# An attention and quantised FFN block: operands transposed on the host, LayerNorm folded into the projection, split queries turned by DMA

### What is the reference?

```python
def layer(x, ctx):                       # x, ctx: (8, 128, 256)
    x = x + xattn(layernorm(x), ctx)
    return x + ffn(layernorm(x))

def xattn(X, enc):                       # 32 query heads, 8 key/value groups, head size 8
    q = X @ Wq.T + bq; k = enc @ Wk.T + bk; v = enc @ Wv.T + bv
    scores = einsum('bgrqd,bgkd->bgrqk', q, k) / sqrt(8)
    scores = where(causal | padding, -inf, scores)
    return (softmax(scores) @ v) @ Wo.T + bo

def ffn(x):
    h = silu(bit_linear(x, w_gate)) * bit_linear(x, w_up)
    return bit_linear(rms_norm(h, ln_weight), w_down)

def bit_linear(x, w):
    # x: round(x * 127 / max|x| of its row), scaled back
    # w: clip(round(w / mean|w|), -1, 1), scaled back
    return einsum('bsh,oh->bso', quant_x(x), quant_w(w))
```

### Which lines change?

The host now hands over x and ctx turned (beside x as it is), all weights turned, one vector of biases, the causal mask in both orientations and the padding in both; the output projection's rows are permuted to suit. TensorE's transposes of x, ctx, of all weights and of the mask are gone, and with them ScalarE's copies of them from PSUM. LayerNorm is folded: the mean is taken out of the columns of Wq once, the projection takes raw x, and the factor rs1 is applied when VectorE reads the result. The split queries no longer pass through TensorE and ScalarE: SyncE issues a DMA transpose of q_st (128 x 1024 fp16) straight into QA. The loads of the FFN weights move from SyncE's queue to ScalarE's, whose program has no wait ahead of them. Rounding of the FFN weights moves from GpSimd to ScalarE and clipping from VectorE to GpSimd; the rounded activations are transposed as fp16 codes and decoded in the copy out of PSUM; the maxima are transposed in fp32 without a copy first.

```diff
@@ SyncE
 sp.dma_start(X[:, 0, :], x[0, :, :]).then_inc(in_x0, 16)
-sp.dma_start(C[:, 0, :], ctx_in[0, :, :]).then_inc(in_c0, 16)
...
+sp.dma_start(XT[:, 0, :, :], xT[:, 0, :, :]).then_inc(in_xt0, 16)
+sp.dma_start(bias_bc[:, :], biases.partition_broadcast(P)).then_inc(in_bias, 16)
...
 sp.dma_start(X[:, 2:B, :], x[2:B, :, :].rearrange("b p h -> p b h")).then_inc(in_x, 16)
+sp.dma_start(XT[:, 2:B, :, :], xT[:, 2:B, :, :]).then_inc(in_xt, 16)
+sp.dma_start(CT[:, 2:B, :, :], cT[:, 2:B, :, :]).then_inc(in_ct, 16)
+sp.dma_start(woT[:, :, :], woT_in).then_inc(in_wo, 16)
+def turn_q(f):
+    sp.wait_ge(q_split, 2 * f + 2)
+    if f >= NBUF:
+        sp.wait_ge(exp_full, 8 * (f - NBUF) + 8)
+    sp.dma_start_transpose(QA[:, f % NBUF, :, :], q_st[:, f % 2, :, :, :].rearrange("p n j s -> p (n j s)")).then_inc(q_land, 16)
+turn_q(0)
+turn_q(1)
 for b in range(B):
     sp.wait_ge(b_free, b_use("m", b) + 1)
     sp.dma_start(QA[MROW:P:Q, b % NBUF, :, :], mT[:, b % 2, :]).then_inc(m_land[b % 2], 16)
+    if b + 2 < B:
+        turn_q(b + 2)
@@ GpSimd
 def split_q(f, h):
     if f >= 2:
-        pool.wait_ge(a_full, a_use("qt", f - 2) + 1)
+        pool.wait_ge(q_land, 16 * (f - 1))
...
-def round_w(n):
...
+def clip_w(n):
+    pool.wait_ge(w_round, n + 1)
+    g.tensor_scalar(wraw(n), wraw(n), ROUND - 1.0, ROUND + 1.0, ALU.max, ALU.min).then_inc(w_clip, 1)
+    pool.wait_ge(w_clip, n + 1)
+    g.tensor_scalar(wquant(n), wraw(n), 1.0, -ROUND, ALU.mult, ALU.add).then_inc(w_quant, 1)
@@ ScalarE
-def evac_xc(f):
-def evac_q(f):
-def evac_wT(n):
...
+def round_w(n):
+    act.wait_ge(wsc_ready, 1)
+    a.activation(wraw(n), wraw(n), ACT.Copy, scale=wscale[:, n // 2:n // 2 + 1], bias=ROUND).then_inc(w_round, 1)
...
 for t, i in HEAD:
     step(t, i)
+    if (t, i) == (-1, 6):
+        act.dma_start(wg_raw[:, :], wgT_in).then_inc(in_ffn[0], 16)
+        act.dma_start(wu_raw[:, :], wuT_in).then_inc(in_ffn[1], 16)
+        act.dma_start(wd_raw[:, :], wdT_in).then_inc(in_ffn[2], 16)
+        act.dma_start(lnw_bc[:, :], lnw.partition_broadcast(P)).then_inc(in_lnw, 16)
@@ VectorE
-def norm1(f):
...
+def centre_wq():
+    v.scalar_tensor_tensor(wqT[:, :, :], ps_max[:, 0, 0:H].unsqueeze(1).to_broadcast([P, KB, H]), -1.0 / H,
+                           wq_in[:, :, :], ALU.mult, ALU.add).then_inc(wq_ready, 1)
 def evac_proj(f):
...
-    v.tensor_tensor(qf[:, f % 2, :], bank[:, 0:H], bq_bc[:, :], ALU.add).then_inc(free, 1)
+    v.scalar_tensor_tensor(qf[:, f % 2, :], ps_a[:, 0:H], rs1[:, f:f + 1], bias_bc[:, 0:H],
+                           ALU.mult, ALU.add).then_inc(a_free, 1)
 def quant_x(b):
...
-    after(v.tensor_scalar(xy[:, b % 2, :], y, rsx[:, b:b + 1], ROUND, ALU.mult, ALU.add))
-    v.tensor_scalar(xq[:, b, :], xy[:, b % 2, :], ROUND, None, ALU.subtract).then_inc(xq_ready, 1)
+    v.tensor_scalar(xy[:, b % 2, :], y, rsx[:, b:b + 1], ROUND + CODE, ALU.mult, ALU.add).then_inc(xy_ready, 1)
@@ TensorE
-def xc_T(f):
-def q_T(f):
-def ternary_T(m):
 def project(f):
...
+        last = mm(ps_a[:, 0:H], XT[:, f, k, :], wqT[:, k, :], start=(k == 0), stop=(k == KB - 1))
 def max_scores(n):
     if pl == 0:
-        pe.wait_ge(a_free, a_use("qt", b) + 1)
+        pe.wait_ge(q_land, 16 * (b + 1))
...
 def h_T(n):
-    last = T.transpose(ps_pv[:, i // (IB // 2), col:col + P], hy[:, n % 2, P * i:P * i + P], id_f[:, :])
+    last = T.transpose(ps_pv[:, n % 2, :].bitcast(F16)[:, P * i:P * i + P],
+                       codes(hy[:, n % 2, P * i:P * i + P]), id_h[:, :])
```

More of the change, by code:

```diff
@@ L38 @@
 MSCALE = 256.0
+CODE = 16896.0
 ROUND = 12582912.0
+STEP, ZERO = 512.0, -1536.0
 LN_EPS, RMS_EPS, QEPS = 1e-5, 1e-6, 1e-5
@@ L212, in xattn_ffn @@
         out_done = sem("out_done")
-        SLOTS = range(-2, B + 4)
-        b_use = {("xc", 1): 0, ("kt", 0): 1, ("proj", 1): 2, ("kt", 1): 3}
+        SLOTS = range(-1, B + 4)
+        A_AT, B_AT = {}, {}
         for t in SLOTS:
-            for kind, b in (("m", t - 1), ("at", t - 3), ("o", t - 3), ("n", t - 2)):
+            for i, kind, b in ((0, "proj", t + 1), (3, "xq", t - 4), (4, "kt", t + 1)):
                 if 0 <= b < B:
-                    b_use[kind, b] = len(b_use)
-        A_AT = {(-2, 1): ("xc", 0), (-2, 3): ("proj", 0), (-1, 3): ("qt", 0),
-                (0, 1): ("xc", 2), (0, 3): ("proj", 2), (0, 5): ("qt", 1)}
@@ L228, in xattn_ffn @@
[L228 to L231, removed]
+                    A_AT[t, i] = (kind, b)
+            for i, kind, b in ((0, "m", t - 1), (2, "at", t - 3), (5, "o", t - 3), (7, "n", t - 2)):
+                if 0 <= b < B:
+                    B_AT[t, i] = (kind, b)
@@ L232, in xattn_ffn, with b_use @@
         a_uses = {use: n for n, (_, use) in enumerate(sorted(A_AT.items()))}
-        FRONT_AT = {**A_AT, **B_AT}
+        b_uses = {use: n for n, (_, use) in enumerate(sorted(B_AT.items()))}
         def a_use(kind, f):
             return a_uses[kind, f]
[L238 to L241, removed]
+        def b_use(kind, f):
+            return b_uses[kind, f]
@@ L244, in xattn_ffn @@
         WP = 1024
[L245 to L257, removed]
+        NWP = 6
+        W_ROUND = {(t, i): n for n, (t, i) in enumerate(((2, 3), (2, 7), (3, 3), (3, 7), (4, 3), (4, 7)))}
@@ L261, in xattn_ffn, with wraw, wquant @@
+        W_CLIP = {(t, i): n for n, (t, i) in enumerate(((2, 5), (3, 1), (3, 5), (4, 1), (4, 5), (5, 1)))}
+        ABS_STEP = {(0, 5): 0, (0, 7): 1, (1, 1): 2}
+        WSUM_SLOT = 2
+        def wraw(n):
+            k, c = divmod(n, 2)
+            return (wg_raw, wu_raw, wd_raw)[k][:, WP * c:WP * c + WP]
+        def wquant(n):
+            k, c = divmod(n, 2)
+            return (wgT, wuT, wdT)[k][:, :, :].rearrange("p a b -> p (a b)")[:, WP * c:WP * c + WP]
         STEPS = [(t, i) for t in SLOTS for i in range(8)]
@@ L264, in xattn_ffn @@
         CUTS = [LAST_EXP, (B + 2, 2), (B + 2, 5), (B + 2, 7), STEPS[-1]]
-        QUANT_STEP = {(b + 4, 1) if b != B - 2 else (B + 1, 7): b for b in range(B)}
-        XQ_STEP = {(B, 6): 0, (B + 1, 0): 1}
+        QUANT_STEP = {(b + 4, 1): b for b in range(B)}
         PERIODS = range(B + 4)
@@ L404, in step @@
-                if i == 3 and 1 <= f < B:
-                    split_q(f, 0)
-                    split_q(f, 1)
-                if i == 4 and t == 0:
-                    key_mask()
-                if i == 3 and 0 <= t - 1 < B:
-                    residual_bias(t - 1)
-                if i == 3 and t == -1:
-                    norm1_scale(2)
-                for n in range(NWP):
-                    if i == 5 and w_slot(n) == t:
-                        round_w(n)
-                    if i == 5 and w_slot(n) == t - 1:
-                        ternary_w(n)
+                if i == 0 and 0 <= t + 1 < B:
+                    split_k(t + 1)
@@ L418, in step @@
+                if i == 1 and 1 <= t + 1 < B:
+                    split_q(t + 1, 0)
+                    split_q(t + 1, 1)
+                if i == 2 and 0 <= t - 3 < B:
+                    residual_bias(t - 3)
+                if i == 2 and 0 <= t + 2 < B:
+                    norm1_scale(t + 2)
+                if i == 5 and t == -1:
+                    key_mask()
+                if (t, i) in W_CLIP:
+                    clip_w(W_CLIP[t, i])
                 if i == 5 and 0 <= t - 3 < B:
@@ L692, in evac_k @@
             def evac_k(f):
-                bank, full, free, uses = front("kt", f)
-                dve.wait_ge(full, uses + 1)
+                dve.wait_ge(a_full, a_use("kt", f) + 1)
                 if f >= NBUF:
@@ L699, in evac_k, with max_bank, weight_scales, normalise @@
                     last = v.tensor_copy(KZ[rows, f % NBUF, :, j, :],
-                                         bank[rows, :].bitcast(F16)[:, 0:NHH * P].rearrange("p (a k) -> p a k", a=NHH))
-                last.then_inc(free, 1)
+                                         a_h[rows, 0:NHH * P].rearrange("p (a k) -> p a k", a=NHH))
+                last.then_inc(a_free, 1)
+            def max_bank(n):
+                b, pl = n // 8, n % 8
+                dve.wait_ge(max_full, n + 1)
+                if n % 8 == 0 and b >= 2:
+                    dve.wait_ge(b_full, b_use("m", b - 2) + 1)
+                v.reduce_max(mx[:, b % 2, :, pl], ps_max[:, n % 2, :].rearrange("p (j k) -> p j k", j=NJ), AX_X).then_inc(max_read, 1)
+            def weight_scales():
+                dve.wait_ge(b_full, b_use("m", WSUM_SLOT - 1) + 1)
+                after(v.tensor_scalar(wmean[:, :], ps_b[:, 256:259], 1.0 / (I * H), QEPS, ALU.mult, ALU.max))
+                v.reciprocal(wscale[:, :], wmean[:, :]).then_inc(wsc_ready, 1)
+            def normalise(b):
+                dve.wait_ge(b_full, b_use("n", b) + 1)
+                src = ps_b[:, :].rearrange("p (n c) -> p n c", c=2 * HD)
+                after(v.reciprocal(rden[:, :], src[:, :, HD]))
+                v.tensor_tensor(at[:, b % 2, :].rearrange("p (n d) -> p n d", d=HD), src[:, :, 0:HD],
```

(167 more changed lines are left out.)

445 lines of the change are left out of this document (133 added, 312 removed).

### Where does the old version spend its time?

How to read it: one execution, slowest core, us unless ns; L and a number is a source line. 1 busy time by engine, 2 the same in 40 slices (tenths; PEclk the granted TensorE clock), 3 DMA queues, 4 the chain that set the end, 5 groups by cost and what they waited for, 6 DMA issues and landing times.

```text
span 177.5 us, 2905 instructions
## 1 busy us (share of the span) xinstructions
PE 152.6 (86%) x926; PEld 83.6 (47%) x929; DVE 136.9 (77%) x341; ACT 101.8 (57%) x176; POOL 90.7 (51%) x177
## 2 busy tenths in 40 slices
PE   4786888999999999999997999989857595898572
PEld 0565525445455555564534455444434154475451
DVE  1697897965985988989979985936389979889922
ACT  2312668743763563564563476367775779599750
POOL 3652835429449518792491600401054896889710
PEclk9999999999999999999999999999999879699999
DMA  5789970000000000000000000000000000010011
GB/s 170 110 277 349 357 296 4 0 4 0 4 2 2 0 6 0 0 2 2 4 2 0 0 6 0 0 2 6 0 0 0 0 2 0 21 44 30 30 59 59
DMA packets 7678, 8.19 MB, mean 46 GB/s; under 512 B 1136, under 2 KB 7280, under 8 KB 7664
## 3 DMA queue, kind: packets, MB, share of 16 engines
q1 hardware_dynamic: 7232, 7.62, 13.8%
q10 hardware_dynamic: 432, 0.39, 0.7%
HBM read 6.90 MB, written 1.05 MB: 45 GB/s over the span
## 4 chain that ended last, share of the span: by engine, by line
PE 57%; DVE 22%; ACT 7%; issue 6%; POOL 5%; DMA 2%; DVEq 0%; POOLq 0%; ACTq 0%
PE ps_pv L966 8%; PE ps_max L939 7%; PE ps_exp L952 7%; PE ps_exp L953 6%; PE ps_max L940 6%; PE ps_b L926 4%; DVE wg_raw L787 3%; PE ps_max L1072 3%; PE ps_a L876 2%; PE ps_exp L1074 2%; DVE xn L714 2%; DVE xn L629 2%; DVE hmx L794 2%; DMA X<-in_x 2%; PE ps_b L1094 2%
## 5 line engine op out<-in xcount | busy, mean ns | idle before, releaser
L497 ACT ACTIVATE PT<-ps_exp 128x512 f32<-128x512 f32 x64 | 37.9, 595 | 27.8 <-PE ps_exp L953 27.8
L663 DVE TENSOR_REDUCE mx<-ps_max 128x4 f32<-128x512 f32 x64 | 43.0, 686 | 11.0 <-PE ps_max L940 10.4
L939 PE MATMUL ps_max<-mask_q,id_b 128*128 128x512 bf16 x64 | 24.5, 383 | 1.7 <-DVE mx L663 1.7
L952 PE MATMUL ps_exp<-mask_k,id_b 128*128 128x512 bf16 x64 | 24.3, 380 | 0.1
L953 PE MATMUL ps_exp<-QA,KZ 128*128 128x512 f16 x64 | 24.3, 379 | 0.0
L940 PE MATMUL ps_max<-KZ,QA 128*128 128x512 f16 x64 | 24.3, 379 | 0.0
L378 POOL TENSOR_SCALAR var<-mv 128x1 f32<-128x1 f32 x8 | 1.8, 223 | 35.7 <-DVE mv L709 35.7
L444 POOL TENSOR_TENSOR wu_raw<-wg_raw,lnw_bc 128x1024 f32<-128x1024 f32 (+1 forms) x8 | 17.8, 2223 | 2.8 <-DVE wg_raw L787 2.8
L966 PE MATMUL ps_pv<-PT,V 128*32 128x512 f32 x128 | 17.0, 605 | 0.5 <-ACT PT L497 0.5
L1072 PE MATMUL ps_max<-wgT,xqT 128*128 128x512 bf16 x29 | 10.6, 445 | 5.9 <-DVE wg_raw L787 5.7
L939 PEld LDWEIGHTS ps_max<-mask_q,id_b 128*128 128x128 bf16 x64 | 6.3, 98 | 15.8 <-issue 6.3
(11 more groups left out here) (168 smaller groups left out, 343.3 us busy)
## 6 DMA issues: line engine op xcount, KB each, us to landing
wg_raw<-in_L_ffn_w_gate SPq DMA_DIRECT2D x1, 1024.0 KB, 10.2
wu_raw<-in_L_ffn_w_up SPq DMA_DIRECT2D x1, 1024.0 KB, 11.7
wd_raw<-in_L_ffn_w_down SPq DMA_DIRECT2D x1, 1024.0 KB, 11.4
out<-Y SPq DMA_DIRECT2D x8, 128.0 KB, 1.7
X<-in_x SPq DMA_DIRECT2D x1, 768.0 KB, 8.4
C<-in_ctx SPq DMA_DIRECT2D x1, 768.0 KB, 10.2
lnw_bc<-in_L_ffn_ln_weight SPq DMA_DIRECT2D x1, 512.0 KB, 9.8
X<-in_x SPq DMA_DIRECT2D x2, 128.0 KB, 3.3
```

Of the source, the lines that this page charges most:

```text
L497: a.activation(PT[:, e % 8, :], ps_exp[:, e % 2, :], ACT.Exp, scale=SC).then_inc(exp_done, 1)
L663: v.reduce_max(mx[:, b % 2, :, pl], ps_max[:, n % 2, :].rearrange("p (j k) -> p j k", j=NJ), AX_X).then_inc(max_read, 1)
L939: mm(dst, id_b[:, :], mask_q[:, b, :].unsqueeze(1).to_broadcast([P, NJ, P]), start=True, stop=False)
L952: mm(dst, id_b[:, :], mask_k[:, b, :].unsqueeze(1).to_broadcast([P, NR, P]), start=True, stop=False)
```

### What were the times without the change?

| | before |
|---|---|
| median of three runs | 182.51 us (180.11 to 182.92) |
| profiled execution, span | 177.5 us |
| TensorE matmul busy | 152.6 us, 86% |
| VectorE busy | 136.9 us, 77% |
| ScalarE busy | 101.8 us, 57% |
| GpSimd busy | 90.7 us, 51% |
| chain that ended last | PE 57%, DVE 22%, ACT 7%, issue 6%, POOL 5%, DMA 2% |

### Faster or slower?

Run time went up by 9.9%.

The kernel takes 197.82 us (median of four runs, 197.71 to 199.4) against 181.88 us before (180.11 to 182.92): ratio 1.099, 95% interval 1.092 to 1.107. Executions come in a fast and a slower state; medians in this document are over all executions of a kernel, ratios over its fast ones, which are all of them but two of eight in the variant with four parts put back and two of four in the last variant (whose fast ones took 176.0 and 178.4 us). The profiled spans are 195.9 and 177.5 us.

The account below looks back on a forecast made before the run. The prediction took TensorE to bound the kernel in the attention stage. Terms: 182.5 - 11 (attention) - 2 (FFN) + 4 (start) = 173.5, less about 1 for the exponentials: 172.5 us, range 161 to 188.

Parts of the forecast that it names:

- What bounds the attention: Attention stage: TensorE bounds it; of some 12 us of transposes removed behind the first scores, 11 us shorten the stage.
- The start: Before the first scores: FFN weights issued at once share the DMA rate; first scores near 22 us, 4 us later.
- The exponentials' late start: First attention slot: the late start of the exponentials shrinks, gaining about 1 us.
- That a DMA transpose is hidden in later slots: Later attention slots: 256 KB transposes, under 1 us each at that rate, have some 7 us of room and stay hidden.
- The FFN: FFN: one VectorE pass per sequence goes and transposes get cheaper, gaining 2 us.
- The way to the other side: Attention: DMA transposes take about 10 us, eight slots wait 3 us more each, +24, 196 us; slower given 0.19.

Follow-up runs that it names:

- the last variant: Changed kernel with query transposes, loads held back, VectorE clip and last transpose put back, plus all quantised-activation transposes in their old places: 179.1 us against 179.96 before.

### Why was the prediction wrong?

The main cause of the measured outcome is the order of the loads. The FFN weights, now issued at once from ScalarE, go ahead of the small first inputs. VectorE stood idle for 8.07 us until a 1 KB load of the padding had landed, 12.1 us after its issue, and then for a 128 KB load of x that landed 13.6 us after its own; the first scores started at 25.9 us instead of 17.9. Holding the weights back, in a kernel with TensorE turning the queries, took the time from 194.5 to 185.8 us: 8.3 of the 14.2 us by which that kernel lay behind the kernel before. The next part is one transpose placed too early in TensorE's program of the FFN (4.1 us), then the DMA transposes (3.7 us).

The forecast missed by 25 us. Its misses, read from the spans, are in another order than the causes of the loss: 14 us in the attention, 9 in the FFN, 4 at the start.

- **What bounds the attention: this step failed first and by most.** I read that TensorE was busy in all 13.00 us of a window, counted 12 us of transposes taken off it behind the first scores, and let 11 of them shorten the stage. From first score to first silu it grew by 3.1 us, from 111.1 to 114.2. Both halves of that term were wrong. First, the 12 us are rows of groups, and neighbouring groups overlap: in this stretch of the kernel before, the rows of all TensorE groups add up to 157.5 us, while TensorE was busy for 106.6. Besides, one more sequence's projections now stand behind the first scores (12.8 us of rows instead of 9.8, some of it at the lower clock), since they moved from two slots ahead to one. TensorE's busy time fell by 3.8 us, not by 12. Second, its idle time rose from 4.5 to 11.4 us: it waits 3.1 us for VectorE's maxima (1.7 before), 2.9 us for the quantised activations, whose transposes the change moved into the slots, and 2.9 us for VectorE's residual sum. A full TensorE shows that it is the limit, not that the next limit is far off. With the DMA transposes, the early loads, the clipping and the last transpose all put back, TensorE is 4.4 us less busy over the whole kernel (148.2 against 152.6), and first to last score still takes 96.3 us, where it was 93.7; with all transposes of quantised activations put back too, it takes 95.5. What holds it there is not settled.
- **The start: right mechanism, half the size.** I expected that the FFN weights, issued at once, share the rate and that the first scores start 4 us late. It was 8.1 us. The mis-sized term is the landing of the inputs. I reckoned the total (8 MB in 23 us) and let the small early loads keep their place. They do not: the loads landed in the order of their issue, and 4.4 MB had been issued ahead of x of the second sequence, some 12.7 us at 348 GB/s (an estimate from the sizes in the issue rows). It took 13.6 us, and at most 3.6 with the weights held back; the padding's 1 KB took 12.1, and 3.9. The first DMA transpose added 6.0 us where the others took 3.1.
- **The exponentials' late start, 1 us to be gained: nothing came.** From the first score to the first matmul for the exponential it was 12.8 us before and 14.4 after. In the execution told of below in which the clock was full when the scores began, it was 12.8 again.
- **That a DMA transpose is hidden in later slots: right.** I estimated some 3 us each and 7 us of room. They landed in 3.1 us; turning the queries on TensorE again left the stretch from first score to first silu at 114.5 us. The rate I worked with, 256 KB in under 1 us, was wrong by a factor of three or more and did not matter there.
- **The FFN: wrong in sign.** I expected a gain of 2 us from cheaper passes; it lost 7.2. I did not follow where the transposes of the last quantised sequences land in TensorE's order. The last one now stands ahead of period 4 and held TensorE for 8.5 us; put back into period 6 it gave 4.1 us, and the FFN went from 55.4 us to 50.7. Some 2 us more than the 48.3 of before remain. GpSimd got two more scalar operations each period (0.27 and 0.26 us), is busy for 35.8 us of the stage instead of 30.8, and follows on itself in the chain there; that this is the cause was not tried.
- **The way to the other side: near in time, wrong in cause.** I named slow DMA transposes, 10 us each, for 196 us. The time came out at 197.8 with transposes of 3.1 us, so that the nearness is luck. I gave slower a chance of 0.19 on that one mechanism alone and never priced the FFN order or a start twice as late.
- **GpSimd's clipping: not in the forecast, and without effect.** It went from 0.69 us on VectorE to 3.64 on GpSimd, six times, and fills the chain of the kernel after. Put back on VectorE, in the kernel with TensorE turning the queries, it changed nothing (194.1 against 194.5 us).

The DMA behaviour is in part what the Trainium skill states in DMA: Bandwidth & Descriptors, section Issuing engines are not separate DMA queues: transfers of different issuing engines run on the same 16 DMA engines and interleave. The trace agrees: with loads issued from both engines the rate was 409 GB/s from 10 to 15 us, and of SyncE's three loads of X only the one issued ahead of the weights kept its speed (3.2 us).

The clock made the holes dearer. From 10 to 25 us TensorE was busy 2.33 of 15 us, and the clock granted at 25 to 30 us was 0.50, so the score matmuls took up to 631 ns, where 379 is usual. In the FFN the granted clock was 0.77 in the mean, against 0.93 before. What the low clock costs at the start can be read from two kernels that are alike up to the end of the attention. TensorE turned the queries in both, and the second also had its last transpose of activations put back. Both had the hole at the start. In the first the clock was 0.50 when the scores began, at 23 us, in the second 1.00; from first score to first silu they took 114.5 and 112.7 us. That is 1.8 us for one execution each, and it shows that the same hole does not always cost it. The mean clock was 0.892 in the kernel after, against 0.981.

### What carries over to other kernels?

Before a load is moved to an idle queue, ask which small, urgent transfers will be issued behind it: here a load of 1 KB waited for megabytes issued before it in another queue, and holding 3.5 MB back behind the last urgent load was worth 8.3 us of 180. The rows of an engine's groups are not its time where neighbours overlap; compare the engine's busy time in the stretch. Work taken off a full engine is a gain only as far as the other engines' waits allow, and an operation that moves in a program written in order must be followed to the slot where it lands, since everything behind it waits too. A share of the chain is not a price: 22 us of clipping stood in or near the chain, and taking them off GpSimd for 4 us on VectorE gave nothing, while 7% in DMA transposes gave 3.7 us.

### What did the runs show of the hardware?

- A tensor_scalar with max and then min on 128x1024 fp32 took 3.64 us on GpSimd and 0.69 us on VectorE; one with mult and add on the same tile, on GpSimd in the kernel before, took 1.12 us, and a pass of the same size with bf16 output 1.04. The Trainium skill, GPSIMD Engine Reference, section Engine selection, calls operations with one input roughly line-rate on GpSimd; for max and min the measurement differs, by a factor of 5.
- A DMA transpose of 128x1024 fp16 from SBUF to SBUF occupied SyncE's queue for 1.24 us and landed after 3.1 us (6.0 while other loads were still under way). With the transposes an execution moved 13422 packets, with TensorE turning the queries 4973.
- Loads issued from ScalarE and SyncE between 2.1 and 3.6 us landed in the order of their issue, whatever the queue and the size: 1 MB at 10.5 and 13.3 us, 1 KB at 15.2, 1 MB at 15.9, 128 KB at 17.1.
